# A state-space and mixture-of-experts kernel: another order of an expert's four units, and B products shared by even and odd units

## What was changed

The four units of an expert are laid out anew: unit 0 holds the second half of the second product of the expert before, and then the first block of this expert's first product; unit 1 blocks 1 and 2; unit 2 block 3 and the gelu; unit 3 the first half of the second product. VectorE makes the B products of all even units, GpSimd those of the odd ones. With this the places of several smaller steps in the chunk are moved, and the weight loads follow the new order. No operation's size changes.

```diff
-ON_DVE = tuple(un for un in range(UNITS) if un % UG in (0, UG - 1))
+ON_DVE = tuple(un for un in range(UNITS) if un % 2 == 0)
...
-LN2_AT, YBAR_AT, T_AT, LOGITS_AT, TOP_AT, COMB_AT, ACC_AT, CT_AT, B2_AT = 4, 6, 7, 8, 9, 10, 10, 11, 12
-ZSILU_AT = 6
+LN2_AT, YBAR_AT, T_AT, LOGITS_AT, TOP_AT, COMB_AT, ACC_AT, CT_AT, B2_AT = 4, 6, 7, 8, 9, 11, 11, 12, 13
+ZSILU_AT = 8
 FFN_AT = 8
-LN_AT, XLN_AT, HN_AT = 0, 3, 10
-X_AT = (11, 12, 15, 16)
-LOAD_AT = 15
-SILU_AT, XP_AT = 18, 19
-DT_AT = {2: (1, 0), 7: (1, 1), 10: (2, 0), 14: (2, 1), 15: (3, 0), 22: (3, 1), 26: (0, 0), 30: (0, 1)}
+FIRST = {0: (0,), 1: (1, 2), 2: (3,), 3: ()}
+GELU_STAGE = 2
+LN_AT, XLN_AT, HN_AT = 0, 4, 10
+X_AT = (11, 12, 14, 15)
+LOAD_AT = 16
+SILU_AT, XP_AT = 16, 18
+DT_AT = {1: (1, 0), 3: (1, 1), 9: (2, 0), 13: (2, 1), 15: (3, 0), 21: (3, 1), 25: (0, 0), 29: (0, 1)}
...
+def second(un):
+    e, s = ffn_stage(un)
+    return {0: ((e - 1) % E, 1), UE - 1: (e, 0)}.get(s)
+
 def ffn_uses(un):
     e, s = ffn_stage(un)
-    return [("w1", e, 2 * s + i) for i in range(2)] if s < 2 else [("w2", e, s - 2)]
+    return ([("w2", *second(un))] if second(un) else []) + [("w1", e, hb) for hb in FIRST[s]]
...
+            def ffn_pe(c, un, ph):
                 e, s = ffn_stage(un)
+                turn = E * (c if un >= FFN_AT else c - 1) + e + TURN0
+                if s == 0:
+                    second_pe(turn - 1, (e - 1) % E, 1, ph)
+                if s == UE - 1:
+                    second_pe(turn, e, 0, ph)
+                first_pe(turn, e, FIRST[s], ph)
...
+            def ffn_act(un, ph):
                 e, s = ffn_stage(un)
+                first_act(e, FIRST[s], ph)
...
                         if un == SILU_AT:
                             silu_act(1 - k, ph)
+                        if un % UE == GELU_STAGE:
+                            gelu_act(ffn_stage(un)[0], ph)
...
-                        f = c if un > FFN_AT else c - 1
-                        if un:
-                            ffn_dve(f, un - 1, ph, last_ph=loop_phase(c - 1) if un - 1 < UE else None)
+                        if un and second(un - 1):
+                            e, half = second(un - 1)
+                            second_dve(c if un > FFN_AT + 1 else c - 1, e, half, ph)
...
                         e, s = ffn_stage(un)
-                        if s == 1:
+                        if s == 0:
+                            ph.wait_full(sync, ("w2", (e - 1) % E, 1))
+                            load_w2(e)
+                        if s == GELU_STAGE:
                             ph.wait_full(sync, ("w1", e, HB - 1))
                             load_w1(e + 1)
-                        if s == 0 and un:
-                            ph.wait_full(sync, ("w2", (e - 1) % E, 1))
-                            load_w2(e)
```

More of the change, by code:

```diff
@@ L67 @@
 CARRIED = FFN_AT // UE
+TURN0 = CARRIED + 2
 KEPT0 = UNITS
@@ L119, in end_uses @@
     return ([("out", s) for s in range(2)]
-            + [n for un in range(FFN_AT) for n in ffn_uses(un)]
+            + [n for un in range(FFN_AT) for n in ffn_uses(un)] + [("w2", E - 1, 1)]
             + [("t", k) for k in range(KD)] + [("lg",), ("ct",)] + [("b2", s) for s in range(2)]
-            + [("last", *n) for e in range(-1, E) for s, k in ((0, e + 1), (1, e + 1), (2, e), (3, e)) if 0 <= k < E
-               for n in ffn_uses((FFN_AT + UE * k + s) % UNITS)])
+            + [("last", "w1", 0, hb) for hb in range(HB)]
+            + [n for e in range(E) for n in
+               ([("last", "w1", e + 1, hb) for hb in range(HB)] if e + 1 < E else [])
+               + [("last", "w2", e, s) for s in range(2)]])
 def place_uses(uses):
@@ L454, in bt_pe @@
                                   stop=True), ("bt", un))
-            def ffn_pe(f, un, ph, g=g, at=()):
-                e, s = ffn_stage(un)
[L458 to L480, removed]
@@ new lines, in first_pe, with second_pe @@
+            def first_pe(turn, e, hbs, ph, at=()):
+                for hb in hbs:
+                    name = (*at, "w1", e, hb)
+                    ph.wait_free(pe, name)
+                    pe.wait_ge(w1_in, 16 * turn)
+                    for k in range(KD):
+                        ins = pe.matmul(ph.tile(name)[:, :], w1b[:, k, tok(hb)], tT[:, k, :], start=(k == 0),
+                                        stop=(k == KD - 1))
+                    ph.full(ins, name)
+            def second_pe(turn, e, half, ph, g=g, at=()):
+                name = (*at, "w2", e, half)
+                ph.wait_free(pe, name)
+                pe.wait_ge(w2_in, 16 * turn)
+                pe.wait_ge(g_done, turn)
+                for i in range(2):
+                    for hb in range(HB):
+                        ins = pe.matmul(ph.tile(name)[:, i * DM:(i + 1) * DM], g[:, hb, tok(2 * half + i)],
+                                        w2b[:, hb * DM:(hb + 1) * DM], start=(hb == 0), stop=(hb == HB - 1))
+                ph.full(ins, name)
@@ L555, in _ @@
                             b2_pe(ph)
-                        ffn_pe(c if un >= FFN_AT else c - 1, un, ph)
+                        ffn_pe(c, un, ph)
                         if un in Z_AT:
@@ L569, in _ @@
             for un in range(FFN_AT):
-                ffn_pe(NCH - 1, un, post)
+                ffn_pe(NCH, un, post)
+            second_pe(E * NCH + TURN0 - 1, E - 1, 1, post)
             t_pe(NCH, post)
@@ L576, in _ @@
                 if e + 1 < E:
[L577 to L581, removed]
+                    first_pe(E * NCH + e + 1 + TURN0, e + 1, range(HB), post, ("last",))
+                for half in range(2 if e >= 0 else 0):
+                    second_pe(E * NCH + e + TURN0, e, half, post, g2[e % 2], ("last",))
         @block.scalar
@@ L682, in decay, with first_act, gelu_act @@
                                    scale=Asc[:, a:a + 1]).then_inc(dA_done, 1)
-            def ffn_act(un, ph, g=g, at=()):
-                e, s = ffn_stage(un)
[L687 to L693, removed]
-                if s == 1:
-                    ph.wait_each_freed(act, [(*at, "w1", e, hb) for hb in range(HB)])
-                    act.activation(g[:, :, :], g[:, :, :], ACT.Gelu).then_inc(g_done, 1)
-                    act.preload_act_table_set(EXP_LN)
+            def first_act(e, hbs, ph, g=g, at=()):
+                for hb in hbs:
+                    name = (*at, "w1", e, hb)
+                    ph.wait_full(act, name)
+                    ph.free(act.activation(g[:, hb, :], ph.tile(name)[:, :], ACT.Identity,
+                                           bias=b1[:, e, hb:hb + 1]), name)
+            def gelu_act(e, ph, g=g, at=()):
+                ph.wait_each_freed(act, [(*at, "w1", e, hb) for hb in range(HB)])
+                act.activation(g[:, :, :], g[:, :, :], ACT.Gelu).then_inc(g_done, 1)
+                act.preload_act_table_set(EXP_LN)
+            def ffn_act(un, ph):
+                e, s = ffn_stage(un)
+                first_act(e, FIRST[s], ph)
             def t_act(ph):
@@ L755, in _ @@
                             t_act(ph)
-                        if un == TOP_AT:
+                        if un == TOP_AT + 1:
                             gate_act(c)
@@ L779, in _ @@
                 ffn_act(un, post)
+                if un % UE == GELU_STAGE:
+                    gelu_act(ffn_stage(un)[0], post)
             ybar_act(NCH)
@@ L787, in _ @@
             for e in range(E):
-                for s in range(2):
-                    ffn_act((FFN_AT + UE * e + s) % UNITS, post, g2[e % 2], ("last",))
+                first_act(e, range(HB), post, g2[e % 2], ("last",))
+                gelu_act(e, post, g2[e % 2], ("last",))
         @block.vector
@@ L856, in gated, with second_dve @@
                 dve.tensor_tensor(zs[:, q, :], ybank[:, :], zs[:, q, :], ALU.mult).then_inc(yg_done, 1)
[L858 to L865, removed]
+            def second_dve(f, e, half, ph, at=()):
+                name = (*at, "w2", e, half)
+                if (e, half) == (0, 0):
                     dve.wait_ge(acc_ready, f + 1)
@@ L868, in ffn_dve @@
                 ph.wait_full(dve, name)
+                dve.wait_ge(acc_add, 2 * (E * f + e + CARRIED + 2) + half)
                 for i in range(2):
                     tb = 2 * half + i
[L871 to L874, removed]
                     ins = dve.scalar_tensor_tensor(acc[:, tb, :], ph.tile(name)[:, i * DM:(i + 1) * DM],
@@ L937, in _ @@
                 dve.memset(v[:], 0.0)
-            dve.memset(acc[:], 0.0).then_inc(acc_add, 2)
+            dve.memset(acc[:], 0.0).then_inc(acc_add, 3)
+            dve.memset(g[:], 0.0).then_inc(g_done, 1)
             dve.memset(held[:, :], 0.0).then_inc(scan_done, SCAN0)
@@ L985, in _ @@
                             gated(c - (q == 0), k if q else 1 - k, (q - 1) % NB, chain)
-                        if un == TOP_AT:
-                            top_dve(ph, chain)
                         scans(cc, pu, (0, 1), ph)
@@ L1003, in _ @@
```

(34 more changed lines are left out.)

## The computation

```python
xz = einsum('bld,ed->bel', layernorm(x), in_proj_w); x_, z = split(xz)
x_ = silu(causal_conv1d(x_, conv_w, conv_b))            # 512 channels, 4 taps
for r in (1, 2):                                       # per branch
    dt, B, C = split(einsum('bdl,kd->bkl', x_, xr_proj_w))
    delta = softplus(dt @ dtr_proj_w + bias)
    h_t = exp(delta_t * A) * h_{t-1} + delta_t * x_t * B_t     # 16 states a channel
    y_r = (sum_n C_t[n] h_t[n] + D_r * x_t) * silu(z)
x = x + (y_1 - y_2) @ out_proj_w.T
t = rmsnorm(layernorm(x)) * norm_weight
combine = softmax over the top 2 of 8 of (t @ gate_w.T), else 0
for e in range(8):
    acc += combine[:, e] * (gelu(t @ w1[e].T + b1[e]) @ w2[e].T + b2[e])
x = x + layernorm(x) + acc
```

## The kernel as it stood

| | |
|---|---|
| median of three runs | 4574.24 us (4570.34 to 4580.65) |
| profiled execution, own time | 4574.71 us |
| its span | 4572.9 us |
| busy share of the span: TensorE, VectorE, GpSimd, ScalarE | 84%, 83%, 76%, 68% |
| scan on VectorE (L847), 2048 times | 1265 ns each; idle ahead of it 326.8 us |
| B product on VectorE (L830), 257 times | 2263 ns each |
| B product on GpSimd (L1043), 257 times | 4534 ns each |
| C product on GpSimd (L1055), 1024 times | 2180 ns each; idle ahead of it 743.8 us |
| copy of a first product on ScalarE (L691), 536 times | 682 ns each; idle ahead of it 317.3 us |
| sum into acc on VectorE (L875), 552 times | 470 ns each; idle ahead of it 191.9 us |
| convolution step on VectorE (L809), 136 times | 756 ns each; idle ahead of it 187.5 us |

### Its profile

The page is one execution under the profiler, slowest core; times in us unless marked ns, Lnnn a source line. Parts: engine busy times, 40 slices in busy tenths (PEclk is TensorE's granted clock), DMA queues, the critical chain, the costliest instruction groups (busy, mean ns, idle before and its releaser), DMA issues. The chain is left out here.

```text
span 4572.9 us, 54758 instructions
## 1 busy us (share of the span) xinstructions
PE 3856.5 (84%) x13450; PEld 1934.8 (42%) x13450; DVE 3776.8 (83%) x4143; ACT 3105.6 (68%) x4810; POOL 3487.4 (76%) x1644
## 2 busy tenths in 40 slices
PE   5888888978888887888889888888879888898877
PEld 2444343433444443444434444444434444343444
DVE  5898988989899897989889897998989898898810
ACT  4677766767777767767667777777667776766633
POOL 3788787978879787877879787797878888797800
PEclk7889988989899889888899888898888988998889
DMA  5354444535445453544445354454535445453411
GB/s 131 98 131 116 107 121 116 143 97 128 110 107 126 111 140 101 132 105 107 121 115 144 97 128 110 107 126 111 140 101 131 106 107 127 111 143 99 120 44 48
DMA packets 210634, 521.90 MB, mean 114 GB/s; under 512 B 45914, under 2 KB 73186, under 8 KB 210116
## 3 DMA queue, kind: packets, MB, share of 16 engines
q1 hardware_dynamic: 210244, 517.63, 44.4%
HBM read 235.26 MB, written 11.67 MB: 54 GB/s over the span
## 5 line engine op out<-in xcount | busy, mean ns | idle before, releaser
L1055 POOL TENSOR_TENSOR ring<-ring,BC 128x1024 f32<-128x1024 f32 x1024 | 2219.7, 2180 | 743.8 <-DVE ring L847 743.8
L847 DVE TENSOR_TENSOR_SCAN ring<-dA,h,ring 128x512 f32<-128x512 f32 x2048 | 2483.7, 1265 | 326.8 <-ACT dA L681 305.6
L681 ACT ACTIVATE dA<-rep,Asc 128x512 f32<-128x512 f32 x2051 | 1366.8, 687 | 869.4 <-DVE ring L847 822.2
L468 PE MATMUL bank<-tT,w1b 128*128 128x512 f32 x2208 | 1170.1, 675 | 203.6 <-DVE u L812 85.0
L477 PE MATMUL bank<-w2b,g 128*128 128x256 f32 x4288 | 1174.8, 436 | 185.7 <-ACT g L696 125.2
L1043 POOL TENSOR_TENSOR ring<-rep,BC 128x2048 f32<-128x2048 f32 x257 | 1165.3, 4534 | 73.0 <-DMA rep<-dd 54.0
L477 PEld LDWEIGHTS bank<-w2b,g 128*128 128x128 f32 x4288 | 929.9, 222 | 532.8 <-issue 366.8
L468 PEld LDWEIGHTS bank<-tT,w1b 128*128 128x128 f32 x2208 | 441.9, 212 | 909.1 <-issue 715.7
L443 PE MATMUL ybank<-ring,sel 128*32 128x512 f32 x4096 | 605.9, 640 | 98.5 <-DVE zs L856 62.1
L830 DVE TENSOR_TENSOR ring<-rep,bank 128x2048 f32<-128x2048 f32 x257 | 581.6, 2263 | 24.9 <-DMA rep<-dd 19.9
L691 ACT ACTIVATE g<-bank,b 128x512 f32<-128x512 f32 x536 | 354.2, 682 | 317.3 <-PE bank L468 315.9
(11 more groups left out here) (117 smaller groups left out, 2272.6 us busy)
## 6 DMA issues: line engine op xcount, KB each, us to landing
rep<-dd SPq DMA_DIRECT2D x2064, 128.0 KB, 2.3
w1b<-in_w SPq DMA_DIRECT2D x138, 512.0 KB, 4.1
w2b<-in_w SPq DMA_DIRECT2D x138, 512.0 KB, 3.5
BC<-bc_rows SPq DMA_DIRECT2D x268, 256.0 KB, 7.3
xln<-in_x SPq DMA_DIRECT2D x18, 512.0 KB, 5.3
out<-acc SPq DMA_DIRECT2D x18, 512.0 KB, 5.7
x<-in_x SPq DMA_DIRECT2D x17, 512.0 KB, 6.1
bc_rows<-dbl SPq DMA_DIRECT2D x17, 128.0 KB, 2.3
```

Of the source, the lines that this page charges most:

```text
L468: ins = pe.matmul(ps[:, :], w1b[:, k, tok(hb)], tT[:, k, :], start=(k == 0), stop=(k == KD - 1))
L681: act.activation(dA[DA_BANK[i]][:, :], rep[:, un // UG % 2, jj, 0, :], ACT.Exp, scale=Asc[:, a:a + 1]).then_inc(dA_done, 1)
L847: dve.tensor_tensor_scan(s, dA[DA_BANK[i]][:, :], s, h[:, k, i:i + 1], ALU.mult, ALU.add).then_inc(scan_done, 1)
L1055: pool.tensor_tensor(products(pu, 2 * half, 2), states(pu, 2 * half, 2), row, ALU.mult).then_inc(hc_done, 1)
```

## A guess before measuring

It took VectorE's work plus standing as the bound. Gains of 9 to 10 and 3 to 4 us a chunk, less perhaps 4, left 8 to 9; 16 times 8.5, about 135 us, gave 4,440 us, between 4,340 and 4,570.

## Timing with the edit

Change in run time: +6.7%.

| | before | after |
|---|---|---|
| median | 4573.3 us (4 runs) | 4880.42 us (4877.04 to 4880.66, 4 runs) |
| ratio, 95% interval | | 1.0667 (1.0649 to 1.0686) |
| profiled execution, its span | 4574.71, 4572.9 us | 4880.42, 4878.6 us |
| VectorE busy in the run | 3776.8 us | 3787.8 us |
| scan waits for a decay tile | 305.6 us | 526.8 us |

The work is almost the same: VectorE is busy 11 us longer in the whole run, and the time grew by 307 us. Nearly all of it went into standing. The first fence has the page's rows of the changed kernel, with the columns of the table before (line, engine, operation, tiles, count, busy us and mean ns, idle us ahead of it and what ended it).

A forecast was written before the change was run, and what follows sets the result against it.

The forecast's parts named there:

- VectorE's work plus its standing makes the time: In the loop no engine is full: of 285 us VectorE is busy for 253 and stands for 32.
- ScalarE's wait for TensorE would shrink by half or more: At ScalarE's copies before the gelu: one copy instead of two, half the products; the wait was some 1.8 us an expert.
- 1.2 of 2.4 us an expert: At the scans behind the gelu: expected cut in the wait for ScalarE's decay tiles, 9 to 10 us a chunk.
- the gain at two of the four convolutions: Two convolutions now follow a VectorE B product, needing x 2.3 us later: 3 to 4 us a chunk saved.
- The strongest way to slower: Unit 0: 5.6 us of matmuls for 3.7 before ScalarE's copy; 1 us reaching scans gives about 4,700 us; slower 0.15.
- GpSimd has room for the new share: In the loop: GpSimd, busy 230 of 285 us, has room for heavy units no longer in pairs.

## Looking back

### Why the prediction was wrong

The main cause of the 307 us is the hand-over between TensorE and ScalarE in the new layout of the expert's units. With the second products no longer waiting for the gelu, in both kernels, the gap between them was 243.5 us; with ScalarE's copies no longer waiting for the first products either it was 125.6. That gives 64 us to the wait for the gelu, 118 to the waits for the first products, and leaves 126; by the intervals of the runs each is uncertain by some 20 us (an estimate), and the split depends on the order in which the waits are taken out. The loss reaches the time mainly through the decay tiles, which ScalarE makes between its other work: the scans' wait for them grew from 305.6 to 526.8 us in the run. The share of the B products had no measurable part: with the old share put back alone the changed kernel took 4874.5 us for 4880.4.

What the 126 us consist of stays open. Two things are seen in the runs without the waits for an expert's products. VectorE has less to do in the unit behind a gelu. And ScalarE still stands longer for the projections of z and x, 290.4 us in the changed kernel for 162.9 in the one before; TensorE makes them behind the expert's matmuls of the same unit.

Point by point:

- That VectorE's work plus its standing makes the time was right. VectorE was busy 3787.8 us for 3776.8 before, and nearly all of the loss is standing: 17.9 of 18.5 us a chunk.
- That ScalarE's wait for TensorE would shrink by half or more is the step that failed first. It grew from 315.9 to 583.5 us in the run. The forecast put the whole wait, some 1.8 us an expert, at the two copies ahead of the gelu. Less than half of it lay there, 6.8 of 15.0 us a chunk, and this part shrank only to 4.8 us, with one copy left. The wait for the expert's first block, at the other end, went from 3.8 to 21.9 us a chunk: ScalarE's first copy stands two units behind the gelu's end instead of three, and in its unit TensorE makes half a second product of 3.7 us before the block. ScalarE stood up to 5.0 us there, and the z copies and both silus, moved to such units or standing there, came behind it.
- That 1.2 of 2.4 us an expert would come off the wait for the decay tile behind the gelu failed too. The waits in the unit behind the gelu went from 14.9 us a chunk, with those behind the z silu, to 16.8. The copy saved is 0.7 us. Against it the unit behind the gelu lost VectorE's gating step, 1.4 us in four of eight experts: in these four the waits went from 3.6 to 9.0 us a chunk, in the other four from 9.7 to 7.7. The forecast counted the B product as VectorE's cover, the work it has to go on with, and did not look for the other operations in that unit. In the changed kernel without waits for an expert's products, putting the gating step back there took the wait of 1.49 us away in the one unit where nothing else disturbed it; the run as a whole became slower, as TensorE's sum waits for that step, so the size of this part was not shown by a time.
- Of the gain at two of the four convolutions, 2.3 us each behind a B product, 2.0 us a chunk came at these two together (4.2 us of waits for 6.2), and the other two lost as much. The convolution's wait for ScalarE's x was 185.0 us in the run before and 192.2 after; ScalarE itself stood 99.2 us for the products of x, 50.4 before.
- The strongest way to slower named the right place, half a second product and a block ahead of ScalarE's copy, and priced it at 1 us in 128 turns, 4,700 us in all. The wait of ScalarE alone grew by 268 us. But it isn't a cost that could be lifted by itself here: with the copy of that block made one unit later, and nothing else, the kernel took 4898.1 us. The waits in the units behind the two silus went, and more came up behind the gelus and in a unit where TensorE then waited for a bank. With the blocks made later, two by two, ScalarE's wait was below that of the kernel before, 276.1 us, and the time still 4807.2 us; the waits behind the gelus were then 24.2 us a chunk.
- That GpSimd has room for the new share held: it was busy 3488.8 us of 4878.6, and the old share changed nothing.

What was not tried: the moved places of the projections, the silus and the step sizes put back one by one, so their part is not told apart from that of the expert's layout. In the run with the later copy the silus, where they were, no longer cost time in the units behind them. Nor was the part of TensorE's clock tried by itself: TensorE was busy 3924.0 us for 3856.5, with 13,466 matmuls in the trace for 13,450.

### What to carry to other kernels

When a step moves by one unit in a software-pipelined loop, look at both ends: what comes before it gains a unit, and the way back to the next round's first step loses one; count for every hand-over how much of the other engine's work lies between giving and taking. What covers a long pass of one engine is everything that the waiting engine has in that unit, small steps too; write the operations of the unit down before and after the move. A wait that was taken away at one place came back at the next hand-over here, so price a layout by the sum over a whole round and not by the wait that one sees.

### What the runs showed of the hardware

TensorE could pay twice for standing. In the changed kernel the 16 matmuls of half a second product took 6.08 us after a stand of 4.97 us, and the next half 3.72 us. Over the run a half took 3.72 us in the median where TensorE had not stood ahead of it (134 halves), and 5.38 us where it had stood 1 us or longer (131). The view of stretches gives the granted clock, the last number but two of each row: 0.50 right behind the stand, which is the 1.2 GHz level, and 1.00, the 2.4 GHz level, later.

```profile
1723.90:1727.90 4.00, 4.00 (x10) 3.20 (x11) 2.49 (x3) 3.86 (x6) 4.00 (x3) 0.50 0.10 22
1731.95:1735.65 3.70, 3.70 (x21) 3.29 (x18) 3.70 (x4) 1.50 (x3) 2.22 (x2) 1.00 0.91 207
```

The table switch of a gelu cost its load and no more: the load at 1720.55 us takes 1.28 us, the gelu starts at 1721.85, its second load at 1723.77 for 1.28 us. The Trainium skill, "ScalarE: Activation LUTs", section "What ACT_TABLE_LOAD costs", has 1283 ns for a load, which the trace agrees with, and a drain of some 1380 ns beside it; here no such gap shows at either load, and the measurement decides: the gelu with its two switches holds ScalarE for 4.5 us.
